# Second expert product with the weights held and the gate from DRAM, in the last stage of an audio tower

### Which function is being tuned?

```python
h = ssm_layers(x)                                   # (128, 93, 64)
h = h + attn(layernorm(h))                          # softmax(q k^T / 8) v in each sequence
x = layernorm(h)
logits = x @ gate_w + gate_b                        # 16 experts
topk_vals, topk_idx = jax.lax.top_k(logits, 2)
topk_w = softmax(topk_vals)
e = relu(einsum('bsh,ehf->bsef', x, w1) + b1)       # 64 -> 128
e = einsum('bsef,efh->bseh', e, w2) + b2            # 128 -> 64
y = x + sum(topk_w * e[topk_idx])
h = h + layernorm(y) * gamma + beta
```

### Which lines change?

The second product now holds w2 (128x64) and streams the hidden values, 372 columns for each of the two halves, into partitions 0 to 63 and 64 to 127 of one PSUM bank: two products for each expert in place of eight. The result has features on partitions, so `scaled`, the accumulator and its start value are 128x372 in place of 93x512, and the gate has to lie along the columns and be the same for 64 partitions: the transposed gates are stored to DRAM and loaded back, broadcast, by eight DMAs for each group (24 KB for each of 128 partitions, in four quarters of the experts). The accumulator is transposed back by TensorE before the final norm. The b2 product is one of 372 columns in place of four of 128. The first hidden product of a group and its ReLU are issued ahead in the last expert of the group before. The attention of a group runs six steps earlier against the experts, the final norm's sums move from step 4 to 9 and its end from 6 to 12; the residual is copied by ScalarE. The gate arithmetic uses the exponentials of all 16 logits.

```diff
+EARLY = 6
+QUARTER = E_FFN // 4
...
-        xn2 = [sb(f"f_xn2_{i}", [LT, GP, 2, D]) for i in range(2)]
+        xn2 = sb("f_xn2", [LT, GP, 2, D])
...
-        gates = [sb(f"f_gates{i}", [LT, SEQS, E_FFN]) for i in range(2)]
+        gates = sb("f_gates", [LT, SEQS, E_FFN])
+        gate_all = [sb(f"f_gate_all{i}", [128, E_FFN, N]) for i in range(2)]
...
-        scaled = sb("f_scaled", [LT, 2, SEQS, D])
-        acc = [sb(f"f_acc{i}", [LT, SEQS, D]) for i in range(2)]
+        scaled = sb("f_scaled", [128, 2, N])
+        base = [sb(f"f_base{i}", [128, N]) for i in range(2)]
+        acc = [sb(f"f_acc{i}", [128, N]) for i in range(2)]
...
         def pipeline(eng, attend, expert, finish):
 
-            last = (PAIRS // GP) - 1
-            for st in range(STEPS):
+            for st in range(STEPS + 1):
                 attend(0, 0, st)
-
...
+            def group(before, k, par, nxt, after):
                 for x in range(E_FFN):
-                    expert(k, par, x)
-                    if nxt is not None:
-                        attend(nxt, 1 - par, x)
+                    expert(k, par, x, nxt)
+                    if x < STEPS - EARLY:
+                        if nxt is not None:
+                            attend(nxt, 1 - par, x + EARLY)
+                    elif after is not None:
+                        attend(after, par, x - (STEPS - EARLY))
                     if before is not None:
                         finish(before, 1 - par, x)
-            group(None, 0, 0, 1)
-            group(0, 1, 1, 2)
+                if nxt is not None:
+                    attend(nxt, 1 - par, STEPS)
...
+        def expert_ahead(k, par, x, nxt, d):
+
+            if x + d < E_FFN:
+                return k, par, x + d
+            return (nxt, 1 - par, x + d - E_FFN) if nxt is not None else None
+
+        ATTEND_STEPS, FINISH_STEPS = 30, 6
...
+                def features(k):
+                    y_src, xd_src = (d.rearrange("(a h) (g t) f -> a (h g) t f", h=GP // 2, g=2)[
+                        bass.ds(k, 1), :, :, :].rearrange("a g t f -> (a t) g f") for d in (mem["y2"], mem["xd2"]))
+                    if positive(k):
+                        sp.wait_ge(sem("attend_step"), k * ATTEND_STEPS - (ATTEND_STEPS - 1))
+                    for c, src in enumerate((y_src, xd_src)):
+                        sp.dma_start(feat[:, c, :, :], src).then_inc(sem("feat"), 16)
+
                 def attend(k, par, st):
...
+                    if st == 0 and isinstance(k, int) and k == 0:
+                        features(0)
+                    if st == EARLY and not (isinstance(k, int) and k == last):
+                        features(k + 1)
+                    if st == 15:
+                        stored = k * 16 + 16
+                        sp.wait_ge(sem("gates_t"), k + 1)
+                        sp.dma_start(mem["gates"][par], gates_t[:]).then_inc(sem("gates_out"), 16)
+                        sp.wait_ge(sem("gates_out"), stored)
+                        for q in range(4):
+                            part = slice(QUARTER * q, QUARTER * (q + 1))
+                            for b in range(2):
+                                src = mem["gates"][par][E_FFN * b + QUARTER * q:E_FFN * b + QUARTER * (q + 1), :]
+                                sp.dma_start(
+                                    gate_all[par][64 * b:64 * b + 64, part, :].rearrange("p x n -> p (x n)"),
+                                    src.rearrange("x n -> (x n)").unsqueeze(0).to_broadcast([64, N * QUARTER])
+                                ).then_inc(sem(f"gate_in{q}"), 16)
...
-                            ins = mm(pE[0:LT, g * 128:(g + 1) * 128], gates_t[:, g * LT:(g + 1) * LT],
-                                     w["b2_t"][:], start=True, stop=True)
-                        ins.then_inc(sem("bias2_ps"), 1)
+                        mm(pG[:, 0:N], w["b2_t"][:], gates_t[:], start=True, stop=True).then_inc(sem("bias2_ps"), 1)
...
-                def expert(k, par, x):
-                    if x == 0:
-                        first(k, par, 0)
-                    if x + 1 < E_FFN:
-                        first(k, par, x + 1)
+                def expert(k, par, x, nxt):
+                    if isinstance(k, int) and k == 0 and x == 0:
+                        first(0, 0, 0)
+                    to = expert_ahead(k, par, x, nxt, 1)
+                    if to is not None:
+                        first(*to)
                     pe.wait_ge(sem("hidden"), k * E_FFN + (x + 1))
                     if positive(k * E_FFN + (x - 1)):
                         pe.wait_ge(sem("scaled"), k * E_FFN + (x - 1))
-                    for g in range(GP):
-                        for b in range(2):
-                            j = 2 * g + b
-                            ins = mm(pF[x % 2][0:LT, j * D:(j + 1) * D],
-                                     hidden[:, x % 2, b, g * LT:(g + 1) * LT], w["w2_t"][:, x, :],
-                                     start=True, stop=True)
+                    for b in range(2):
+                        ins = mm(pF[x % 2][64 * b:64 * b + 64, 0:N], w["w2_t"][:, x, :], hidden[:, x % 2, b, :],
+                                 start=True, stop=True)
                     ins.then_inc(sem("expert_ps"), 1)
-                pipeline(pe, attend, expert, nothing)
+
+                def finish(k, par, st):
+                    if st == 6:
+                        pe.wait_ge(sem("summed"), k * E_FFN + E_FFN)
+                        for g in range(GP):
+                            ins = tr(pE[0:LT, g * 128:(g + 1) * 128], acc[par][:, g * LT:(g + 1) * LT], ident[:])
+                        ins.then_inc(sem("fin_ps"), 1)
+                pipeline(pe, attend, expert, finish)
...
+                def relu(k, par, x):
                     act.wait_ge(sem("hidden_ps"), k * E_FFN + (x + 1))
                     if positive(k * E_FFN + (x - 1)):
                         act.wait_ge(sem("expert_ps"), k * E_FFN + (x - 1))
...
+                def expert(k, par, x, nxt):
+                    if isinstance(k, int) and k == 0 and x == 0:
+                        relu(0, 0, 0)
+                    to = expert_ahead(k, par, x, nxt, 1)
+                    if to is not None:
+                        relu(*to)
...
-                        then(v.tensor_scalar(top[:, 5, :], top[:, 4, :], 1.0, None, ALU.add))
-                        then(v.reciprocal(top[:, 2, :], top[:, 5, :]))
-                        then(v.tensor_tensor(top[:, 3, :], top[:, 4, :], top[:, 2, :], ALU.mult))
-                        then(v.tensor_tensor(gates[par][:], pick[:, 0, :, :], over(top[:, 2, :]), ALU.mult))
-                        then(v.tensor_tensor(code[:], pick[:, 1, :, :], over(top[:, 3, :]), ALU.mult))
-                        v.tensor_tensor(gates[par][:], gates[par][:], code[:], ALU.add).then_inc(sem("gates"), 1)
+                        then(v.tensor_tensor(code[:], code[:], expo[:], ALU.mult))
+                        then(v.tensor_reduce(top[:, 2, :], code[:], AX.X, ALU.add))
+                        then(v.reciprocal(top[:, 3, :], top[:, 2, :]))
+                        v.tensor_tensor(gates[:], code[:], over(top[:, 3, :]), ALU.mult).then_inc(sem("gates"), 1)
...
-                        v.tensor_tensor(start[par][:], xn2[par][:].rearrange("p g b e -> p (g b) e"),
-                                        pE[0:LT, :].rearrange("p (j e) -> p j e", j=SEQS),
-                                        ALU.add).then_inc(sem("start"), 1)
+                        if positive(k - 1):
+                            dve.wait_ge(sem("summed"), k * E_FFN - (2 * E_FFN - 1))
+                        v.tensor_tensor(base[par][:], pG[:, 0:N], xn2_t[par][:], ALU.add).then_inc(sem("base"), 1)
                         assert made["attend_step"] == ATTEND_STEPS, made
 
-                def expert(k, par, x):
+                def expert(k, par, x, _):
+                    if x % QUARTER == 0:
+                        dve.wait_ge(sem(f"gate_in{x // QUARTER}"), k * 32 + 32)
                     dve.wait_ge(sem("expert_ps"), k * E_FFN + (x + 1))
-                    if x == 0:
-                        dve.wait_ge(sem("gates"), k + 1)
...
-                    v.tensor_tensor(scaled[:, x % 2, :, :], pF[x % 2][0:LT, :].rearrange("p (j e) -> p j e", j=SEQS),
-                                    gates[par][:, :, x:x + 1].to_broadcast([LT, SEQS, D]),
+                    v.tensor_tensor(scaled[:, x % 2, :], pF[x % 2][:, 0:N], gate_all[par][:, x, :],
                                     ALU.mult).then_inc(sem("scaled"), 1)
 
                 def finish(k, par, st):
...
-                    if st == 4:
-                        dve.wait_ge(sem("summed"), k * E_FFN + E_FFN)
-                        norm_sums(then, "3", acc[par][:], fin_c, fin_s)
-                    if st == 6:
+                    if st == 9:
+                        dve.wait_ge(sem("fin_ps"), k + 1)
```

(104 more changed lines are left out.)

4 lines of the change are left out of this document (1 added, 3 removed).

### What did one profiled run look like?

One profiled execution on the slowest core, in us unless ns is written; L12 is line 12 of the kernel. 1 busy time (PEld: TensorE's weight loads), 2 busy tenths in 40 slices (PEclk: granted clock), 3 DMA queues, 4 the chain that ended last, 5 costly groups with the idle time before them and its releaser, 6 DMA issues. The chain is left out here.

```text
span 7888.5 us, 282729 instructions
## 1 busy us (share of the span) xinstructions
PE 7045.1 (89%) x101760; PEld 6034.1 (76%) x101760; DVE 6568.7 (83%) x3888; ACT 4411.1 (56%) x10788; POOL 3113.2 (39%) x5617
## 2 busy tenths in 40 slices
PE   5999999989998999989898988999989897898998
PEld 4778787878877888778777777777877776676676
DVE  5989999989999999899888888888888887556554
ACT  3666666666666666666666665666666564222221
POOL 4334343434333433334444444444444442223322
PEclk9999999999999999999999999999999998657765
DMA  3555555555555555555545555455555553000000
GB/s 98 129 132 134 133 133 132 135 132 134 133 131 133 132 133 133 131 134 138 137 135 134 137 132 139 132 137 134 142 136 135 136 135 101 6 10 10 10 7 7
DMA packets 786980, 895.62 MB, mean 114 GB/s; under 512 B 415339, under 2 KB 706824, under 8 KB 771680
## 3 DMA queue, kind: packets, MB, share of 16 engines
q1 hardware_dynamic: 786144, 882.34, 42.5%
HBM read 704.89 MB, written 439.27 MB: 145 GB/s over the span
## 5 line engine op out<-in xcount | busy, mean ns | idle before, releaser
L613 DVE TENSOR_TENSOR_SCAN hst<-dec,psD 128x1024 f32<-128x1024 f32 x2688 | 5894.9, 2264 | 715.2 <-ACT psD L562 652.6
L445 PE MATMUL psD<-rhs_u,lhs_b 108*128 108x96 bf16 (+1 forms) x26880 | 2878.1, 295 | 559.2 <-DMA rhs_u<-u_parts_mem 242.0
L445 PEld LDWEIGHTS psD<-rhs_u,lhs_b 108*128 108x128 bf16 (+1 forms) x26880 | 2278.2, 134 | 1113.3 <-issue 600.3
L569 ACT ACTIVATE dec<-psA 128x496 f32<-128x496 f32 x5376 | 2879.7, 589 | 40.6 <-PE psA L461 10.8
L461 PE MATMUL psA<-rhs_a,w_a 72*128 72x124 bf16 x21504 | 1824.6, 228 | 1.4 <-ACT dec L569 1.0
L461 PEld LDWEIGHTS psA<-rhs_a,w_a 72*128 72x128 bf16 x21504 | 1562.7, 109 | 4.6 <-ACT dec L569 3.2
L476 PE MATMUL psY<-hst,mix 128*16 128x128 f32 x43008 | 1507.1, 280 | 2.3 <-DVE hst L613 2.3
L562 ACT ACTIVATE psD<-hst 128x32 f32<-128x32 f32 x2304 | 520.4, 226 | 1469.9 <-PE psD L445 1468.8
L476 PEld LDWEIGHTS psY<-hst,mix 128*16 128x16 f32 x43008 | 1090.7, 96 | 177.6 <-issue 17.2
L655 POOL TENSOR_TENSOR mix<-c_pad,side 128x96 f32<-128x96 f32 x896 | 284.0, 355 | 1093.9 <-PE psY L476 1092.6
L972 PEld LDWEIGHTS f_pF<-f_w_t,f_hidden 128*93 128x93 f32 x4096 | 544.2, 232 | 195.5 <-issue 195.5
(11 more groups left out here) (148 smaller groups left out, 5030.4 us busy)
## 6 DMA issues: line engine op xcount, KB each, us to landing
lhs_b<-b_parts_mem SPq DMA_DIRECT2D x1344, 135.0 KB
b_parts_mem<-b_parts_mem SPq DMA_DIRECT2D x448, 288.0 KB, 3.6
rhs_a<-d_parts_mem SPq DMA_DIRECT2D x896, 104.6 KB
rhs_u<-u_parts_mem SPq DMA_DIRECT2D x1344, 67.5 KB
b_parts_mem<-parts_b SPq DMA_DIRECT2D x224, 288.0 KB, 4.4
u_parts_mem<-u_parts_mem SPq DMA_DIRECT2D x448, 144.0 KB, 3.7
d_parts_mem<-d_parts_mem SPq DMA_DIRECT2D x448, 139.5 KB, 3.4
y_mem<-yev SPq DMA_DIRECT2D x3136, 6.0 KB
```

The lines of the kernel that those rows point to most:

```text
L445: ins = mm(out[:, 1 + q:2 + q + PIECES * (T - 1):PIECES, :], lhs_b[par][0:KROWS * T, c, q, sec, :], rhs_u[par][0:KROWS * T, 0:T, c, q, sec ...
L569: a(dec[:, i % 3, m * EB:(m + 1) * EB, 1:SLOTS], psA[m][:, 0:EB * RUN].rearrange("p (e t) -> p e t", t=RUN), ACT.Exp).then_inc(s["exp_done ...
L613: nc.vector.tensor_tensor_scan(hst[:, blk % 3, h * EH:(h + 1) * EH, :].rearrange("p e t -> p (e t)"), dec[:, i % 3, :, :].rearrange("p e t ...
```

### How fast was the old version?

| what | value |
|---|---|
| time, median of 3 runs | 7855.84 us (7827.95 to 7887.8) |
| profiled execution: its own time, span | 7890.34 us, 7888.5 us |
| busy over the span | PE 89%, PEld 76%, DVE 83%, ACT 56%, POOL 39% |
| first hidden product of group 0 starts | 6731.14 us |
| 7200:7400 us, the last stage: PE, DVE, ACT, POOL busy | 180.08, 111.65, 44.85, 61.46 us |
| granted clock in the same 200 us | 0.68 |
| 7100:7700 us: gate multiplies L1137 on 93x512 | 137, mean 684 ns |
| the same: expert sums L1172 on POOL, 93x512 | 128, mean 1334 ns |
| the same: ReLU L1005 on ACT, 128x744 | 137, mean 879 ns |
| the same: DVE subtract L1074, 93x372 out of PSUM | 9, mean 542 ns |
| the same: PE busy in the second product L972, in the first L957 | 299.4 us, 173.4 us |

### Faster or slower?

Run time went down by 4.4%.

The changed kernel takes 7522.62 us (median of 4 runs, 7505.89 to 7545.77); the kernel before, 7865.08 us (4 runs). The ratio is 0.9555, 95% interval 0.9512 to 0.9599: 4.5% faster, where 2.6% had been forecast with a range that ended at 7540 us. The profiled execution took 7511.4 us with a span of 7509.6 us.

The account below looks back on a forecast made before the run. Last stage taken as bound by TensorE at 1.2 GHz for most experts, by VectorE around attention. Saving 16 x 13 = 208, less 8 for the prologue: 7856 - 200 = 7656 us; predicted 7650, between 7540 and 7770.

Parts of the forecast that it names:

- The price of the new product: Last stage, second product of each expert: column halves overlap, so 1.54 us at 1.2 GHz, 3.08 us an expert, 1.16 less.
- Eleven to twelve experts of sixteen stay at 1.2 GHz: Last stage: 11 to 12 of 16 experts lie in slow stretches, so the change saves about 13 us of a group.
- The new order of the work brings nothing but 8 us of prologue: Prologue of the last stage: grows by six attention steps and a DMA, some 8 us once.
- VectorE's bunched stretch stays as it is: Around heavy attention steps: VectorE gains 16 x 0.14 us, but its sum, near 41 us a group, stays bunched.
- The gates land in time: Gate loads of the last stage: 3 MB asked for seven experts ahead, some 20 us, should land in time.
- the forecast's strongest way to a slower kernel: Last stage: halves in sequence, 2.48 us, gaining 0.22 an expert; gates 5 us late: 7888 us; slower by over 1%: 0.04.

### Why was the prediction right in direction and too small?

The kernel became 4.5% faster (7522.62 us against 7865.08), and the forecast was 7650 us, 2.6%. The main cause of the measured outcome is TensorE's clock. With the old second product the last stage ran at a granted clock of 0.68, with the change at 0.89, where 0.50 is 1.2 GHz and 1.00 is 2.4 GHz. From the first gate multiply to the last, about 49 of 71.3 us for 16 experts ran at 1.2 GHz before and about 10 of 47.3 us after. That shortened every product of the stage, not only the one that was rewritten: over 6900:7400 us the mean of one instruction of the first hidden product fell from 754 to 585 ns, its shape unchanged. Two kernels with the same order of the work and the same layout, and with TensorE times for an expert of 2.23 and 2.28 us at 2.4 GHz, took 49.4 us for 16 experts (the new product issued twice, clock 0.96) and 58.5 us (the old product, clock 0.75 to 0.76). With the new product once it is 47.3 us. So of the 11.2 us that the product brings in the new order, some 8 or 9 come with the clock where TensorE's own time for an expert is all but the same, and 2.1 with issuing the product once and not twice. Pauses do not explain the first part: TensorE stood still for 42 of 500 us with the new product twice, and for 16 with the old one. The split is rough: the kernel with the product twice was run once, and its clock is above the changed kernel's (0.96 against 0.89). These figures for 16 experts are taken from the first to the last gate multiply of one profiled execution each.

Step by step:

- **The price of the new product** was forecast as 1.54 us at 1.2 GHz, since two halves of the array's columns would work at once. Right: it took 1.51 us at 1.2 GHz and 0.85 us at 2.4 GHz, and issued twice 1.47 us, where four products one behind the other would take 4 x 0.62 = 2.5 us (the second projection of the attention, a full product of 372 columns, stands with 0.62 us in the chain at 2.4 GHz). The Trainium skill, page TensorEngine Tiling (Array Packing), section Available Configurations, lists 128x64 as two tiles of the array. The trace agrees that the pair overlaps, but not in full: it takes 0.78 us from start to start at 2.4 GHz, more than the 0.62 us of one product and less than the 1.24 us of two in a row.
- **Eleven to twelve experts of sixteen stay at 1.2 GHz**, and so the change is worth 13 us for 16 experts. This step failed. The forecast took the stretches at 1.2 GHz as given, because TensorE was full in them. They were no property of the stretch. Before, the clock fell behind a pause of 2.00 us and then stayed down for 47 us (34 to 65 us in other places), under the old product, until the wide projections of the attention ran. Behind the last fall, where no projections follow, it stayed down for 118.6 us, to the end. After the change, it fell behind a pause of 2.70 us and was back within 12 us. Put alone into the old kernel, the new product made 54.3 us for 16 experts out of 71.3, a gain of 17.0 us and not 13, at a clock of 0.81 (7592.72 us, ratio 0.9634). With the new order too the gain was 24.0 us.
- **That it is the clock, shown by more work**: the kernel before with one more product of 372 columns and a full 128x128 weight in each expert, which does nothing else, became faster, 7739.37 us, ratio 0.9855, at a clock of 0.93; with it in four experts of sixteen the ratio was 0.9936. A theory by which a full TensorE loses its clock expects 8050 us or more there. The Trainium skill, page TensorE: Matmul & The Clock Gate, section What's actually happening, has it that "the default state is throttled, and activity releases the throttle". By that rule more work on TensorE can give a higher clock, and these runs agree: 0.65 before, 0.93 with the product added. The recorded busy time is not a safe sign of that release: before, windows of 6 us with 6.00 us busy stand at 0.50.
- **The new order of the work brings nothing but 8 us of prologue**, as the forecast had no other term for it. Half right. The prologue grew by 7.6 us. But the order and the new layout without the new product brought 2.5% (7682.58 us, ratio 0.9752), 58.5 us for 16 experts out of 71.3. TensorE paused less (busy 484 of 500 us against 460), and the wide projections came 5 or 6 experts behind the fall of the clock, where before they came 6 to 12 behind, so that the slow stretches lasted 27 to 31 us and not 34 to 65. The two parts do not add up: 3.7% and 2.5% alone, 4.5% together, as both shorten the same slow stretches. On top of the product the order is worth 0.8% by the two ratios, 0.9634 and 0.9555, and 7.0 us for 16 experts by the profiled executions; the two ratios come from different sets of runs (the kernel before took 7891.41 and 7865.08 us in them), and the intervals overlap, so that this size is rough.
- **VectorE's bunched stretch stays as it is.** Right in that VectorE is still full in part of the group (5.88 of 6 us busy in 7018:7024 us); over 400 us it is now busy 301, against 229 before. As the attention was moved against the experts, no run shows the stretch by itself.
- **The gates land in time.** Right: no wait for them stands among the waits in 500 us of the changed kernel. The DMA share stands at 0.90 to 1.02 for 12 us of a group, and nothing waits for it.

Of the forecast's strongest way to a slower kernel, column halves that run one after the other and gate loads that come late, neither part occurred.

It was not tried which property of the old product fails to bring the clock back: its 64 moving columns, its weight load for each, or both. Nor was the order tested apart from the layout with features on partitions.

### What carries over to other kernels?

Before a stretch at half clock is priced as given, look for what TensorE did where the clock fell and where it rose; here a pause of 1.35 to 3.08 us stood before each fall shown above, and the new second product or full products of 372 columns before each return. A pause alone does not tell: one of 2.35 us in the changed kernel was followed by no fall. A product rewritten into few wide ones can be worth more than its own time, since it lifts the clock of its neighbours. A cheap probe is to add a wide product that is overwritten: if the kernel gets faster, as here by 1.5%, the clock was a large part of what bound it. A kernel that stays the same or gets slower does not rule the clock out, since the added work costs time too.

### What did the hardware show that was not expected?

- Extra TensorE work made a kernel faster: 16 products of 0.62 us added to each group, 9.9 us, and the group went from 71.3 to 63.1 us.
- The record of TensorE as full does not tell its clock: 6.00 of 6 us busy at 0.50 with 16 short instructions and 16 weight loads for each second product; at 1.00 in other windows of the same group.
- Two products of 64 output columns in the two column halves take 0.78 us from start to start at 2.4 GHz, where one full product of the same 372 columns takes 0.62.
